# A graph layer kernel on one core: edges and node tiles taken from the last to the first, and three and two items a turn instead of two and three

## Chip, core and metric

One core of one Trainium2 chip. The metric is the device time of one execution in microseconds (us).

## What is computed

6250 nodes with 256 features, 100000 edges sorted by destination. The reference, cut to its flow:

```python
dst = (6250 * uniform((100000,)) ** 2.0)      # sorted; src is uniform
xn = layernorm(x)
# two graph layers; each: mean over the incoming edges of a node, then two matrices
mean = segment_sum(h[src], dst, 6250) / max(count, 1)
h = relu(mean @ W1l.T + b1 + xn @ W1r.T);  gnn = mean(h) @ W2l.T + b2 + h @ W2r.T
# linear attention over all nodes, layer norm, MLP with GELU, layer norm
mix = ln2(MLP(ln1(attention(xn) + xn)) + ln1(...))
x = x + gnn + mix
x = x + ffn(layernorm(x))        # 1024 hidden, one of 8 experts for each node
```

Because a destination is 6250 times the square of a uniform number, the low nodes have most of the edges: the nodes below n receive sqrt(n/6250) of them.

## The kernel before

**Tiles, superchunks, items.** Nodes lie in 49 tiles of 128. Edges are taken in 197 superchunks of 4 x 128 edges (the last is empty, the one ahead of it has 2 of its 4 chunks). For each chunk GpSimd (POOL) issues one indirect DMA (line L572) that gathers 128 rows of 512 f16 numbers into the buffer G, a ring of 4 superchunks. An item is a pair of a superchunk and a tile which it touches: as a superchunk at a tile's edge belongs to two, there are 197 + 48 = 245 items in a layer. For an item VectorE (DVE) builds a one-hot matrix S of 128 x 512 (L707) and TensorE (PE) multiplies it with the gathered rows and adds up in PSUM, with four matmuls (L1270) and in layer 1 four narrow ones that count (L1268). When an item is the last of its tile, every engine runs its part of `finish1` (layer 1) or `finish2` (layer 2). The finish is a pipeline over tiles: at the finish of tile t, PE does the transposes of t, the first matrices of t-1 and later matrices of t-2 (in layer 2 also t-3); three more finishes follow the last item of each layer.

**Order.** With s = 14/sqrt(t) superchunks in tile t (from the distribution: 196 x (sqrt((t+1)/49) - sqrt(t/49))), tile 0 has 28 superchunks, tile 10 has 4.4, tile 48 has 2.0. The work goes from tile 0 up.

**Stages of layer 1.** The stream of items is cut into turns, and each turn carries a part of other work. Stage A: 49 turns of `ITEMS_A` = 2 items; each turn computes keys, values and queries of one node tile and adds up the attention sums (L1327 is the accumulation at a turn's head). Stage B, the MLP stage: 49 turns of `ITEMS_B` = 3 items; each turn runs attention (L1351), layer norm and MLP (L1372 is its last matrix) of one node tile, in `turn_b`. Layer 2 has 49 turns of 5 items; its `finish2` holds the 256 x 1024 hidden layer and the gate logits. PE takes a turn's work in program order.

**What holds POOL.** The gathers of superchunk c wait until PE has done the items of superchunk c-4 (the ring). Layer 2 reads the table hh_d that the finishes of layer 1 store (L1093), so its first gather waits for all 49 stores. SyncE relays each landing to PE.

**Ahead of layer 1** SyncE loads x (L479 to L484), ScalarE normalizes the tiles, and SyncE stores them as xh_d (L511). **Between turns 2 and 3 of layer 2** (`SPLIT_AT` = 3) DVE splits the experts' bias into bf16 parts (L688 to L691). After layer 2 come the routing and 56 slots of expert matmuls.

Of the kernel before, what the change touches and what calls it, by code (L numbers as in the profile page):

```python
# [23 lines left out]
P = 128  # L24
# [4 lines left out]
SC = 4  # L29
# [10 lines left out]
ITEMS_A, ITEMS_B, ITEMS_2 = 2, 3, 5  # L40
# [118 lines left out]

def build(nc, x, srcL, dstL, dst_tail, w, out):  # L160
    with ExitStack() as ctx:
# [107 lines left out]
        xb = Gf[:, GROUP * C:2 * GROUP * C].rearrange("p (t c) -> p t c", c=C)  # L269
# [155 lines left out]
        def body_items(e, body, n, nu, first):  # L425
# [33 lines left out]
        def chunks(c):  # L459
            return range(c * SC, min((c + 1) * SC, CHUNKS))  # L460
# [9 lines left out]
        def _(e):  # L470
# [3 lines left out]
            for g in range(GROUP):  # L474
                if g == GROUP - 1:
                    e.wait_ge(p_setup, 1)
                lo_t, hi_t = g * GROUP, (g + 1) * GROUP
                if g < GROUP - 1:
                    e.dma_start(res[:, lo_t:hi_t, 0:C],  # L479
                                x[lo_t * P:hi_t * P, :].rearrange("(t p) c -> p t c", p=P)).then_inc(d_x[g], 32)  # L480
                else:
                    e.dma_start(res[:, lo_t:hi_t - 1, 0:C],
                                x[lo_t * P:(hi_t - 1) * P, :].rearrange("(t p) c -> p t c", p=P)).then_inc(d_x[g], 16)
                    e.dma_start(res[0:LAST_ROWS, hi_t - 1, 0:C], x[(hi_t - 1) * P:N, :]).then_inc(d_x[g], 16)  # L484
# [18 lines left out]
            for g in range(TILES // GROUP):  # L503
                for n, (a, b) in enumerate(STORED):
# [5 lines left out]
                    at = slice(g * (GROUP * P) + a * P, g * (GROUP * P) + b * P)  # L510
                    e.dma_start(xh_d[at, :].rearrange("(t p) c -> p t c", p=P), xhl[:, a:b, :]).then_inc(d_xst[n], 16)  # L511
# [5 lines left out]
            def relay(layer, c):  # L517
                e.wait_ge(d_g[c % RING], landed(layer, c))
# [21 lines left out]
        def _(e):  # L540
            e.memset(res[:, TILES - 1, :], 0.0).then_inc(p_setup, 1)
            e.iota(ii[:, 0:P], pattern=[[1, P]], base=0, channel_multiplier=0).then_inc(p_const, 1)
            e.iota(ii[:, P:P + 2], pattern=[[1, 2]], base=0, channel_multiplier=2).then_inc(p_const, 1)
            e.iota(ii[:, P + 2:P + 3], pattern=[[1, 1]], base=0, channel_multiplier=1).then_inc(p_const, 1)
            e.iota(ik[:], pattern=[[1, 2 * P]], base=0, channel_multiplier=0).then_inc(p_const, 1)
            e.iota(it[:], pattern=[[P, TILES]], base=0, channel_multiplier=1).then_inc(p_const, 1)
# [5 lines left out]
            for layer in range(2):  # L552
                table = (xh_d, hh_d)[layer]
                if layer == 0:
                    for u in range(len(STORED)):
                        e.wait_ge(d_xst[u], 16 * (TILES // GROUP))
# [6 lines left out]
                for c in range(SUPER):  # L563
                    r = c % RING
                    if c >= RING:
                        if r == 0:
                            word = e.value_load(free_words[0:1, c // RING - 1:c // RING], min_val=0, max_val=(1 << 24) - 1)
# [30 lines left out]
        def _(e):  # L598
# [34 lines left out]
            for j in range(2):  # L633
                step(e.tensor_scalar(cmp, klast, iof[:, P + j:P + j + 1], None, ALU.is_lt))
                step(e.tensor_reduce(ckc[:, j:j + 1], cmp, AX.X, ALU.add))
# [3 lines left out]
            step(e.tensor_copy(fw, last_t[:, :, 0]))  # L639
            for n in range(1, RING):  # L640
                step(e.scalar_tensor_tensor(fw, last_t[:, :, n], float(64 ** n), fw, ALU.mult, ALU.add))
# [3 lines left out]
            def moments(g):  # L645
                e.wait_ge(d_x[g], 32)
# [35 lines left out]
            step(e.tensor_scalar(tv[:], tf, float(P), None, ALU.mult))  # L682
# [16 lines left out]
            e.sem_inc(s_gb2, 1)  # L699

# [47 lines left out]
            for first, i in turns(e, TILES):  # L748
                items = body_items(e, i, 0, ITEMS_A, 0)
# [104 lines left out]
            def read_items(i):  # L854
                items = body_items(e, raw(i), 1, ITEMS_B, TILES * ITEMS_A)
# [41 lines left out]
            def turn2(i):  # L897
                items = body_items(e, i, 2, ITEMS_2, 0)
# [141 lines left out]
        def _(e):  # L1040
# [19 lines left out]
            for i in range(TILES):  # L1060
# [3 lines left out]
                if g:  # L1064
# [6 lines left out]
                    e.wait_ge(d_xst[stored], g * 16)  # L1071
# [13 lines left out]
            def finish1(t):  # L1085
# [5 lines left out]
                def store(t):  # L1091
                    VB1.wait(e, "hlo", t)
                    e.dma_start(hh_d[bass.ds(tile(e, t) * P, P), :], HL[:]).then_inc(d_h, 16)  # L1093
# [425 lines left out]
```

## Time and profile before

| | |
|---|---|
| time, median of 3 runs | 2630.78 us (2622.49 to 2632.07) |
| the profiled execution | 2629.55 us, of it 2627.7 us span |
| mean granted clock of TensorE | 0.874 |
| busy, share of span | PE 76%, POOL 63%, DVE 43%, ACT 21% |
| stretches (us) | setup to 85, layer 1 85 to 1186, layer 2 1186 to 2297, routing to 2346, experts to 2618 |

The profile is of one execution. "Busy" of POOL counts the time in which it writes the descriptors of a gather, not the 0.30 us between two of them. The clock is given in parts of 2.4 GHz: 0.50 is the level of 1.2 GHz, 1.00 that of 2.4 GHz, and a number between them is a mean over a stretch with both.

### The profile page before, as it was taken

The page shows a single profiled execution, that of the slowest core. Times are in us where ns is not written, and L with a number is a line of the kernel's source. Part 1 is how long each engine was busy: PE and PEld are TensorE (multiplying, and loading weights), DVE is VectorE, ACT ScalarE, POOL GpSimd, SP SyncE. Part 2 cuts the span into 40 slices and gives each one's busy share as a digit, 9 for nine tenths or more (in the row PEclk, how much of TensorE's full clock was granted, in tenths as well). Part 3 has the DMA queues.
Part 4 walks back from the last instruction along what each step waited for, and adds up shares of the span by engine and source line. Part 5 has one row for each costly group of instructions (what it writes and reads, how often), then busy time and mean ns, then how long its engine had stood idle before and what let it go on. Part 6 is the DMA issues. An engine that isn't in the chain of part 4 may idle for free.

```text
span 2627.7 us, 47147 instructions
## 1 busy us (share of the span) xinstructions
PE 1992.1 (76%) x9589; PEld 1199.0 (46%) x9590; DVE 1127.0 (43%) x3223; ACT 556.0 (21%) x1269; POOL 1667.3 (63%) x1721
## 2 busy tenths in 40 slices
PE   3566678878888888883344567778888898959998
PEld 1233445545555555551111234344444445548886
DVE  5422223347677777763212222334444444362221
ACT  6423333422222222220000001111122122201110
POOL 2677777777777666637777777777766665114442
PEclk9988889989999999995555778889999999879999
DMA  5534434444444443423334344444444444225551
GB/s 178 163 112 116 114 115 118 121 120 130 126 129 128 121 121 117 120 72 98 107 116 122 116 134 133 143 131 155 141 150 136 148 136 147 70 92 166 166 166 68
DMA packets 154313, 332.52 MB, mean 127 GB/s; under 512 B 34181, under 2 KB 88423, under 8 KB 154245
## 3 DMA queue, kind: packets, MB, share of 16 engines
q0 software_dynamic: 85824, 248.21, 32.3%
q10 hardware_dynamic: 42630, 58.35, 6.4%
q1 hardware_dynamic: 25794, 25.32, 3.1%
q14 instruction: 52, 0.43, 0.1%
q8 instruction: 13, 0.21, 0.0%
HBM read 273.97 MB, written 58.72 MB: 127 GB/s over the span
## 4 chain that ended last, share of the span: by engine, by line
PE 48%; POOL 17%; issue 16%; DMA 7%; DVE 4%; ACT 3%; DVEq 2%; ACTq 1%; POOLq 1%; SPq 1%
POOL G L572 17%; PE bank L456 16%; PE bank L1270 11%; PE bank L1469 7%; DMA G<-hh_d,edges 3%; PE bank L1457 2%; PE bank L1276 2%; PE bank L1408 2%; DMA mbuf<-qT_d 2%; PE bank L1372 2%; PE bank L1293 1%; PE bank L1297 1%; DMA G<-xh_d,edges 1%; PE bank L1351 1%; DVE S L707 1%
## 5 line engine op out<-in xcount | busy, mean ns | idle before, releaser
L572 POOL DMA_INDIRECT G<-hh_d,edges x782 | 755.1, 966 | 344.7 <-issue 224.3
L572 POOL DMA_INDIRECT G<-xh_d,edges x782 | 776.5, 993 | 294.4 <-issue 225.9
L1270 PE MATMUL bank<-G,S 128*128 x1960 | 618.5, 443 | 319.7 <-SPq L519 243.1
L707 DVE SCALAR_TENSOR_TENSOR S<-edges,tv,iota 128x512 f16<-128x512 f16 x490 | 344.4, 748 | 436.3 <-PE bank L1270 301.1
L1270 PEld LDWEIGHTS bank<-G,S 128*128 128x128 f16 x1960 | 208.2, 106 | 629.7 <-issue 491.9
L1268 PE MATMUL bank<-ones,S 128*128 128x1 f16 x980 | 166.3, 170 | 110.2 <-SPq L519 107.0
L456 PE MATMUL bank<-fw,x1T 128*128 128x512 f32 x392 | 196.9, 625 | 0.0
L1268 PEld LDWEIGHTS bank<-ones,S 128*128 128x128 f16 x980 | 95.6, 98 | 135.6 <-issue 106.9
L586 POOL DMA_INDIRECT out_dram<-G,node_s x56 | 57.0, 1018 | 146.8 <-DVE G L1021 144.1
L714 DVE TENSOR_SCALAR lo<-bank,RC 128x256 f32<-128x256 f32 x98 | 47.3, 483 | 219.8 <-PE bank L1270 218.1
L581 POOL DMA_INDIRECT res<-hx_d,node_g x56 | 53.9, 963 | 110.2 <-DVEq L1008 93.4
L456 PE MATMUL bank<-big,mbuf 128*128 128x512 f32 x196 | 116.1, 725 | 0.0
L1197 ACT ACTIVATE x1T<-bank 128x256 f32<-128x256 f32 x49 | 18.8, 383 | 439.3 <-PE bank L1276 439.3
L456 PEld LDWEIGHTS bank<-fwg,abuf 128*128 128x128 f32 x784 | 95.8, 193 | 24.0 <-issue 23.0
L1021 DVE SCALAR_TENSOR_TENSOR G<-bank,prob_s,res 128x256 f32<-128x256 f32 x56 | 27.1, 484 | 180.3 <-PE bank L1471 180.3
L1469 PE MATMUL bank<-big,abuf 128*128 x448 | 102.9, 383 | 0.0
L1211 ACT ACTIVATE mbuf<-bank 128x512 f32<-128x512 f32 x98 | 58.5, 597 | 207.5 <-PE bank L456 207.5
L1469 PE MATMUL bank<-big,mbuf 128*128 x448 | 101.4, 379 | 0.0
L456 PEld LDWEIGHTS bank<-fw,x1T 128*128 128x128 f32 x392 | 67.2, 191 | 70.6 <-issue 70.6
L456 PE MATMUL bank<-x1T,big 128*128 128x128 f32 x392 | 58.7, 294 | 44.0 <-ACT x1T L1160 44.0
L456 PE MATMUL bank<-fwg,abuf 128*128 128x8 f32 x784 | 91.3, 252 | 0.8 <-ACT abuf L1203 0.8
L1469 PEld LDWEIGHTS bank<-big,abuf 128*128 128x128 f32 x448 | 84.2, 193 | 10.6
(216 smaller groups left out, 2897.5 us busy)
## 6 DMA issues: line engine op xcount, KB each, us to landing
hx_d<-mbuf ACTq DMA_DIRECT2D x49, 512.0 KB
G<-xh_d,edges POOLq DMA_INDIRECT x782
G<-hh_d,edges POOLq DMA_INDIRECT x782
big<-in_fwd_dram SPq DMA_DIRECT2D x8, 1024.0 KB, 6.1
qT_d<-abuf ACTq DMA_DIRECT2D x49, 128.0 KB
hh_d<-HL ACTq DMA_DIRECT2D x49, 128.0 KB
mbuf<-qT_d ACTq DMA_DIRECT2D x49, 128.0 KB
hx_d<-res ACTq DMA_DIRECT2D x49, 128.0 KB
```

Of the source, the lines that this page charges most:

```text
L456: ins = eng.matmul(out_ap, a, b, start=(n == 0), stop=(n == len(pairs) - 1))
L572: e.indirect_dma_start(G[:, r, n % SC, :], None, table, bass.IndirectOffsetOnAxis(ap=srcx[:, n:n + 1], axis=0)).then_inc(d_g[r], 16)
L581: e.indirect_dma_start(RB[:, u, :], None, hx_d, bass.IndirectOffsetOnAxis(ap=node_g[:, i:i + 1], axis=0)).then_inc(d_rb[u], 16)
L586: e.indirect_dma_start(out, bass.IndirectOffsetOnAxis(ap=node_s[:, i:i + 1], axis=0), o_sb[:, u, :], None, bounds_check=N - 1, oob_is_err= ...
L707: VI.done(e.scalar_tensor_tensor(S[:, u, :, :], dst[:, bass.ds(c * SC, SC)].unsqueeze(2).to_broadcast([P, SC, P]), tv[:, bass.ds(k, 1)], i ...
L1211: AG2.done(e.activation(Hb[:, b * 512:b * 512 + 512], pb[4 + b][:], ACT.Gelu), f"g{b}")
L1268: e.matmul(CNT[:, 0:1], S[:, u, j, :], ones16[:, 0:1], start=False, stop=False, skip_group_check=True)
L1270: ins = e.matmul(AGG[:], S[:, u, j, :], G[:, bass.ds(slot, 1), j, :].rearrange("p a c -> p (a c)"), start=False, stop=False, skip_group_ch ...
L1276: ins = e.transpose(bank[:, off + h * P:off + (h + 1) * P], a[:, h * P:(h + 1) * P], ident[:])
L1372: ins = e.matmul(o, a, b, start=(n == 0), stop=(n == len(out2) - 1), skip_group_check=True)
L1408: ins = e.transpose((CNT, B7)[b][:, q * P:(q + 1) * P], Hb[:, (b * 4 + q) * P:(b * 4 + q + 1) * P], ident[:])
L1469: e.matmul(acc, (HT, HT2)[u % 2][:, j, :], wd[:, j, bass.ds(ex, 1), :].rearrange("p a c -> p (a c)"), start=(j == 0), stop=False)
```

## The change

Chunks, superchunks and tiles are counted from the end. Loop index t now stands for the rows of node tile 48 - t; all tables of items are built for the reversed order. Since the first two superchunks are now the padded ones, POOL gathers nothing for the first and two chunks for the second, and a part of G is cleared at the start. Reversing rows needs one DMA for each tile where one DMA had moved several: 49 loads of x and 49 stores of xh_d. Stage A has 3 items a turn, stage B 2. Layer 2 keeps its 5 items a turn, and `SPLIT_AT` stays 3.

```diff
-ITEMS_A, ITEMS_B, ITEMS_2 = 2, 3, 5
+ITEMS_A, ITEMS_B, ITEMS_2 = 3, 2, 5
...
+def rows(t):
+
+    return slice((TILES - 1 - t) * P, (TILES - t) * P)
...
         def chunks(c):
-            return range(c * SC, min((c + 1) * SC, CHUNKS))
+
+            first = (SUPER - 1 - c) * SC
+            return range(min(first, CHUNKS), min(first + SC, CHUNKS))
...
-                if g < GROUP - 1:
-                    e.dma_start(res[:, lo_t:hi_t, 0:C],
-                                x[lo_t * P:hi_t * P, :].rearrange("(t p) c -> p t c", p=P)).then_inc(d_x[g], 32)
...
+                for t in (*range(g * GROUP + 1, (g + 1) * GROUP), g * GROUP):
+                    if t > 0:
+                        e.dma_start(res[:, t, :], x[rows(t), :]).then_inc(d_x[g], 16)
...
-                    e.dma_start(xh_d[at, :].rearrange("(t p) c -> p t c", p=P), xhl[:, a:b, :]).then_inc(d_xst[n], 16)
+                    for u in range(a, b):
+                        e.dma_start(xh_d[rows(g * GROUP + u), :], xhl[:, u, :]).then_inc(d_xst[n], 16)
...
-                out.append((k, t, within(e, (k - t) & 255, SUPER - 1), last))
+                c = t + (SUPER - 1 - k) if natural else k - t
+                out.append((k, t, within(e, c & 255, SUPER - 1), last))
...
             for first, i in turns(e, TILES):
-                items = body_items(e, i, 0, ITEMS_A, 0)
+                items = body_items(e, i, 0, ITEMS_A, 0, True)
```

What the change moves on SyncE's queue ahead of layer 1 (res is the tile of x in the core, xh_d the table in memory, ck_d and tv the table of items). Before:

```order
L479 DMA res<-in_x_dram 128x7x256 x6
L482 DMA res<-in_x_dram 128x6x256
L484 DMA res<-in_x_dram 106x256
L487 DMA ck_d<-ckc 128x2
L489 DMA tv<-ck_d 128x256
L492 DMA edges<-in_srcL_dram 128x788
L511 DMA xh_d<-G 128x2x512 x2
L511 DMA xh_d<-G 128x3x512
```

And now (its lines have other numbers):

```order
L486 DMA res<-in_x_dram 128x256 x6
L489 DMA res<-in_x_dram 106x256
L486 DMA res<-in_x_dram 128x256 x42
L492 DMA ck_d<-ckc 128x2
L494 DMA tv<-ck_d 128x256
L497 DMA edges<-in_srcL_dram 128x788
L516 DMA xh_d<-G 128x512 x49
```

Eight loads became 49 and 21 stores became 49, each of one tile; their place in the queue is the same.

On DVE, the head of the first turn of stage B (S is the one-hot matrix of one item; L808 on is the attention's division and layer norm). Before:

```order
L707 REGISTER_ALU x3
L707 ISA
L707 SCALAR_TENSOR_TENSOR S<-edges,tv,iota 128x512
L707 REGISTER_ALU x5
L707 ISA
L707 SCALAR_TENSOR_TENSOR S<-edges,tv,iota 128x512
L707 REGISTER_ALU x5
L707 ISA
L707 SCALAR_TENSOR_TENSOR S<-edges,tv,iota 128x512
L808 TENSOR_SCALAR mbuf<-bank 128x8
L811 RECIPROCAL mbuf<-mbuf 128x8
```

And now:

```order
L717 REGISTER_ALU x3
L717 ISA
L717 SCALAR_TENSOR_TENSOR S<-edges,tv,iota 128x512
L717 REGISTER_ALU x2
L717 ISA
L717 REGISTER_ALU
L717 ISA
L717 SCALAR_TENSOR_TENSOR S<-edges,tv,iota 128x512
L818 TENSOR_SCALAR mbuf<-bank 128x8
L821 RECIPROCAL mbuf<-mbuf 128x8
```

One S has left each turn of stage B; it stands in a turn of stage A, which has three of them. PE's items have moved in the same way.

## Rows read from the trace of the kernel before

**Rows 1.** By stretch: busy PE, PEld, DVE, ACT, POOL; clock; DMA; GB/s

```profile
85.00:600.00 515.00, 379.24 (x1877) 223.22 (x1878) 174.37 (x412) 174.39 (x393) 387.43 (x390) 0.87 0.42 122
...
880.00:1150.00 270.00, 234.43 (x1403) 151.11 (x1401) 197.66 (x634) 64.66 (x187) 179.69 (x182) 0.99 0.41 119
...
1930.00:2250.00 320.00, 286.42 (x1295) 157.11 (x1293) 142.82 (x432) 68.00 (x134) 202.44 (x210) 0.94 0.46 143
```

**Rows 2.** POOL's waits, 85 to 880 us: us in total, times, longest

```profile
POOL G L572 <- PE bank L1270: 22.2, 28, 3.9
```

**Rows 3.** POOL's waits, 880 to 1186 us

```profile
POOL G L572 <- PE bank L1270: 40.5, 20, 5.5
...
POOL G L572 <- DMA hh_d<-HL: 34.9, 1, 34.9
```

**Rows 4.** POOL's waits, 1186 to 1930 us

```profile
POOL G L572 <- PE bank L1270: 24.1, 34, 4.4
```

**Rows 5.** POOL's waits, 1930 to 2251 us

```profile
POOL G L572 <- PE bank L1270: 61.3, 30, 6.0
```

**Rows 6.** POOL's timeline at the layers' ends: start, duration, [idle before]

```profile
1149.56 1.01 POOL L572 DMA_INDIRECT G<-xh_d,edges  x1 [0.30 <-issue]
...
1185.51 0.94 POOL L572 DMA_INDIRECT G<-hh_d,edges  x1 [34.93 <-DMA hh_d<-HL]
...
1186.76 0.95 POOL L572 DMA_INDIRECT G<-hh_d,edges  x1 [0.31 <-issue]
...
2249.07 1.30 POOL L572 DMA_INDIRECT G<-hh_d,edges  x1 [0.30 <-issue]
```

**Rows 7.** PE's timeline in stage B, about 650 to 670 us

```profile
650.69 1.02 PE L1372 MATMUL bank<-big,mbuf 128*128 128x256 f32 x4
...
659.26 1.10 PE L1372 MATMUL bank<-big,mbuf 128*128 128x256 f32 x4
...
664.75 1.07 PE L1293 MATMUL bank<-w,xTs 128*128 128x256 f32 x4
...
669.64 0.38 PE L1270 MATMUL bank<-G,S 128*128 x1
```

**Rows 8.** How many tiles finish in stage A: DVE L725, 85 to 592 us

```profile
L725 DVE TENSOR_SCALAR cntv<-bank x11: 147/158/159, 242.6 to 584.8; 128x1 f32<-128x1 f32 x11
```

**Rows 9.** PE's timeline in stage A, one turn

```profile
514.85 0.61 PE L1327 MATMUL bank<-mbuf,abuf 128*128 128x129 f32 x4
...
517.90 0.17 PE L1268 MATMUL bank<-ones,S 128*128 128x1 f16 x1
...
519.83 0.61 PE L1327 MATMUL bank<-mbuf,abuf 128*128 128x129 f32 x4
```

**Rows 10.** PE's timeline: layer 1's last item, layer 2's end

```profile
1170.20 0.38 PE L1270 MATMUL bank<-G,S 128*128 x1
...
2262.14 1.03 PE L1270 MATMUL bank<-G,S 128*128 x4 [0.28 <-issue]
...
2296.19 0.18 PE L456 MATMUL bank<-bias,ones 3*128 3x8 bf16 x1
```

**Rows 11.** PE's timeline: an item early in layer 2

```profile
1203.58 1.88 PE L1270 MATMUL bank<-G,S 128*128 x4 [3.74 <-SPq L519]
```

**Rows 12.** DVE's timeline: heads of two turns late in layer 2

```profile
2097.05 3.40 DVE L707 SCALAR_TENSOR_TENSOR S<-edges,tv,iota 128x512 f16<-128x512 f16 x5 [2.06 <-PE bank L1270]
...
2122.63 3.40 DVE L707 SCALAR_TENSOR_TENSOR S<-edges,tv,iota 128x512 f16<-128x512 f16 x5 [1.52 <-issue]
```

**Rows 13.** DVE's timeline: the split of the experts' bias

```profile
1242.36 0.81 DVE L688 CAST w2r<-big 3x1024 bf16<-3x1024 f32 x1 [0.63 <-issue]
...
1251.29 0.68 DVE L691 CAST w<-big 3x1024 bf16<-3x1024 f32 x1
```

**Rows 14.** SyncE's stores L511: ns min/median/max; then us to landing

```profile
L511 SPq DMA_DIRECT2D xh_d<-G x21: 359/360/487, 27.1 to 81.6; - x21
...
DMA to landing us min/median/max: 2.1/2.5/5.8
```

More of the change, by code:

```diff
@@ L517, in relay @@
             def relay(layer, c):
-                e.wait_ge(d_g[c % RING], landed(layer, c))
+                if landed(layer, c):
+                    e.wait_ge(d_g[c % RING], landed(layer, c))
                 e.sem_inc(s_ready, 1)
@@ L633, in _ @@
             for j in range(2):
[L634 to L635 removed]
+                step(e.tensor_scalar(cmp[:, 0:SUPER - 1], klast[:, 0:SUPER - 1], iof[:, P + j:P + j + 1], None, ALU.is_ge))
+                step(e.tensor_reduce(ckc[:, j:j + 1], cmp[:, 0:SUPER - 1], AX.X, ALU.add))
             e.sem_inc(s_ck, 1)
             last_t = tlf[0:1, 0:RING * TILES].rearrange("p (g r) -> p g r", r=RING)
[L639 removed]
+            step(e.tensor_scalar(fw, last_t[:, :, RING - 1], -1.0, float((TILES - 1) * sum(64 ** n for n in range(RING))),
+                                 ALU.mult, ALU.add))
             for n in range(1, RING):
[L641 removed]
+                step(e.scalar_tensor_tensor(fw, last_t[:, :, RING - 1 - n], -float(64 ** n), fw, ALU.mult, ALU.add))
             step(e.tensor_copy(free_words[:], fw))
@@ L699, in _ @@
             e.sem_inc(s_gb2, 1)
+            step(e.memset(xnS, 0.0))
             def one_hots(items, layer):
@@ L897, in turn2 @@
             def turn2(i):
-                items = body_items(e, i, 2, ITEMS_2, 0)
+                items = body_items(e, i, 2, ITEMS_2, 0, True)
                 one_hots(items, 1)
@@ L1092, in store @@
                     VB1.wait(e, "hlo", t)
-                    e.dma_start(hh_d[bass.ds(tile(e, t) * P, P), :], HL[:]).then_inc(d_h, 16)
+                    at = rows(t).start if isinstance(t, int) else within(e, (TILES - 1 + t.less) * P - t.base * P, (TILES - 1) * P)
+                    e.dma_start(hh_d[bass.ds(at, P), :], HL[:]).then_inc(d_h, 16)
                 def meanT(t):
@@ L1135, in _, with load_b, next_loads @@
             e.wait_ge(d_q, OPENED + 16 * TILES)
-            def load_b(i, last=False):
-                at = i if isinstance(i, int) else within(e, raw(i), TILES - 1 if last else TILES - 2)
-                if last:
+            def load_b(i):
+                if isinstance(i, int) and i == 0:
                     e.dma_start(xnS[0:LAST_ROWS, :], x[(TILES - 1) * P:N, :]).then_inc(d_lx, 16)
                 else:
-                    e.dma_start(xnS, x[bass.ds(at * P, P), :]).then_inc(d_lx, 16)
-                e.dma_start(qS, qT_d[bass.ds(at * P, P), :].rearrange("p (h t) -> p h t", h=CH)).then_inc(d_lq, 16)
+                    at = rows(i).start if isinstance(i, int) else within(e, (TILES - 1 + i.less) * P - i.base * P, (TILES - 2) * P)
+                    e.dma_start(xnS, x[bass.ds(at, P), :]).then_inc(d_lx, 16)
+                q = i * P if isinstance(i, int) else within(e, raw(i), TILES - 1) * P
+                e.dma_start(qS, qT_d[bass.ds(q, P), :].rearrange("p (h t) -> p h t", h=CH)).then_inc(d_lq, 16)
             load_b(0)
-            def next_loads(i, last=False):
+            def next_loads(i):
                 VD.wait(e, "s", i)
                 PMt.wait(e, "t", i)
-                load_b(i + 1, last)
+                load_b(i + 1)
             def turn_b(i, stage):
```

44 lines of the change are left out of this document (20 added, 24 removed).

## Prediction

> **What bounds the kernel now.** I read the busy time by stretch first, then POOL's waits, then the timelines of POOL, PE and DVE at the places that the waits name. Through both layers POOL issues 782 gathers, and two gathers start 1.25 us apart when nothing holds it (1185.51 and 1186.76) [rows 6]. So 782 of them take 978 us, and a superchunk of four takes 5.0 us. Layer 1's gathers run from 85 to 1150.6 us, layer 2's from 1185.5 to 2250.4 [rows 6]: 1065 us each. POOL's pace is therefore the floor of either layer, and what can be won above it is what POOL waits. Each recorded wait holds the ordinary 0.30 us gap [rows 6], which I take off.
>
> - Layer 1, 85 to 880 us: 22.2 - 28 x 0.30 = 13.8 us [rows 2]; 880 to 1186: 40.5 - 20 x 0.30 = 34.5 us [rows 3]. Together 48.
> - Layer 2, up to 1930 us: 24.1 - 34 x 0.30 = 13.9 us [rows 4]; then 61.3 - 30 x 0.30 = 52.3 us [rows 5]. Together 66.
> - Between the layers 34.9 us [rows 3].
>
> All of the waits within a layer are for PE (L1270). They crowd where tiles are small: from 880 to 1150 us PE is busy 234 of 270 us, from 1930 to 2250 it is 286 of 320 [rows 1]. There each tile brings a finish for only two superchunks of gathers. So before the change each layer is POOL's in its first part and PE's in its last.
>
> **Step 1, stage B in layer 1.** A turn of stage B without a finish is 650.69 to 659.26, 8.57 us with 3 items. The next turn gets from its head to the end of its first item in 664.75 - 659.26 = 5.49 us, so an item costs (8.57 - 5.49) / 2 = 1.54 and the MLP's part 3.95. A finish is 664.75 to 669.64, 4.9 us [rows 7]. A tile of s superchunks has s + 1 items, so before it costs PE (s + 1) x 8.57 / 3 + 4.9 = 7.8 + 2.86 s against POOL's 5.0 s. With s = 14 / sqrt(t) PE is slower from s = 3.6 down, that is from tile 15 to 48. At s = 2.0 the lag is 3.5 us a tile, on average some 1.6; 33 tiles give 53 us. The ring lets PE fall some 3 superchunks behind, 15 us, ahead of a POOL wait: 38 us are left. The trace has 34.5, so the sum is of the right size.
>
> After, stage B has the other end of the tiles. Stage A finished 10 or 11 tiles in its 98 items (11 by 592 us) [rows 8]; by the same count the 147 items of the new stage A hold 39 tiles and 108 superchunks, and the 98 items of the new stage B hold 10 tiles (of s = 4.4 to 28) and 88. A turn of 2 items costs PE 3.95 + 2 x 1.54 = 7.0, a tile 3.5 x (s + 1) + 4.9 = 8.4 + 3.5 s against 5.0 s: slower than POOL only at s below 5.6, tiles 10 to 7, with a lag of 1.8 falling to 0, some 4 us, which the ring covers. POOL needs 88 x 5.0 / 49 = 9.0 us a turn, PE 7.0 and a fifth of a finish, 8.0.
>
> **Step 2, stage A.** Its turn adds 514.85 to 517.90, 3.05 us, to the items, and two items take 1.93 (517.90 to 519.83) [rows 9]. The item was 0.97 here and 1.54 in stage B; three items cost between 2.9 and 4.6. In the middle, 3.8, a turn is 6.9 and a tile 2.3 x (s + 1) + 4.9 = 7.2 + 2.3 s. PE is slower below s = 2.7, from tile 27 on: 1.8 us a tile at the end, 0.9 on average for 21 tiles, 19. The first three tiles carry only the first parts of the finish, which takes some 4 off. The ring's 15 covers this nearly. With items at 0.97 nothing is left, at 1.54 some 10 us. DVE's third S (0.7 us of the 3.40 for five [rows 12]) has cover in PE's 4.9 us of finish.
>
> I take 14 us of POOL's waits for all of layer 1, which is what the first 795 us show now [rows 2]: **-34 us** (-46 to -15).
>
> **Step 3, between the layers.** The last gather ends at 1150.57 [rows 6], but the last item at about 1170.4 [rows 10], since PE is three superchunks behind; then the drain of three finishes and the store takes 15.1 us to 1185.51. After, the last tile has 28 superchunks and PE has caught up. An item early in layer 2, where POOL leads, starts 2.6 us after its last gather (1203.58 [rows 11], with the twelfth gather ending near 1185.51 + 12 x 1.25 + 0.5 for three slow ones = 1201) and takes 1.0 to 1.9. So 35 becomes 2.6 + 1.9 + 15.1 = 20 us: **-15 us** (-17 to -8; the drain at a lower clock is the worse end).
>
> **Step 4, layer 2.** The turns are the same 5 items; only their order is reversed. Late in the layer a turn with two finishes takes 25.6 us (2097.05 to 2122.63 [rows 12]), 12.8 a tile, where POOL needs 10.1. This lag now stands at the start. It neither grows nor shrinks by being moved, and the ring's 15 us are given once in either order. Four things differ.
> - The split of the experts' bias holds DVE from 1242.36 to 1251.97, 9.6 us [rows 13]. PE had nothing to do then but wait for gathers. Now turn 2 is in the dense part, PE's next S is behind the split, and the cover is gone: +9.6.
> - The first three tiles have light finishes and so do not lag: 3 x (12.8 - 10.1) = -8.
> - The first items start at the lower clock (1.88 us against 1.03 for an item [rows 10, 11]), some +3.
> - The end: the last item is done 12.8 us after the last gather (2250.37 to 2263.17), after it is 2.6 + 1.9: -8. The drain then takes 33.0 us (to 2296.37) [rows 6, 10]. It starts at the lower clock now, and the first stretch costs some 4 more: +4.
>
> Together **+1 us** (-12 to +20).
>
> **Step 5, ahead of layer 1.** The loads of x go from 8 DMAs to 49, the stores from 21 to 49. A store takes 0.36 us to issue and lands in 2.1 to 5.8 [rows 14]. Forty-nine issues are 18 us, spread over the same bytes. The stores are issued beside ScalarE's normalization, and only the last group ends the stage, with two issues more, 0.7 us. **+1 us** (0 to +10). The clearing of G on POOL and of the x buffer on DVE lie in idle time. Routing and experts stay as they are, since the 56 slots do.
>
> **Sum.** -34 - 15 + 1 + 1 = -47. The profiled execution took 2629.55 us, 1.85 outside its span, and the median of the runs is 2630.78, 0.05% more. 2629.6 - 47 = 2582.6, so I say 2582 us.
>
> **The clock, weighed.** Stage A before has turns in which PE waits for gathers each time, and its mean granted clock is 0.87, against 0.99 from 880 to 1150 us [rows 1]. It falls to the lower level in some of these waits, and POOL's waits stay at 13.8 us all the same [rows 2]. The Trainium skill (TensorE: Matmul & The Clock Gate, HAM oscillation) describes a kernel whose TensorE waits for a DMA in every step and therefore starts every step at the lower clock. By that rule the new stage B, where PE waits for POOL in each turn, would run wholly at 1.2 GHz, 49 x (14.4 - 9.0) = 265 us more than the sum (the first rival's turn), 2847 us; the trace agrees in part only, with its 0.87.
>
> **Rivals.**
> - *The clock makes stage B PE's own* (slower). An item at the lower level costs 1.88 against 1.03 [rows 10, 11], 1.8 times. Such a turn of stage B would take 8.0 x 1.8 = 14.4 us against POOL's 9.0. Break-even for the whole change is 47 / 49 = 1.0 us more a turn, a turn of 10.0: that is where 31% of the turns run wholly at the lower level. With half of them a turn is 11.2, the stage 108 us longer, the time 2690; a third gives 2637. For it: the 0.87 of stage A. Against it: PE that is late no longer waits, and stays at the higher level. Chance 0.07.
> - *Layer 2 pays for its new order.* The dense part comes while the ring is empty and S, the split and the clock come together; each of the four items at its bad end gives +20 instead of +1, or more where SyncE's and DVE's waits stack: 2601 to 2610. For it: PE waits for S at the head of such turns already. Chance 0.17.
> - *Stage A takes the waits over.* If its items cost as in stage B and the turns with two finishes scatter, POOL waits 35 us in layer 1 instead of 14: 2603. Chance 0.10.
> - *No gain*: POOL's waits move and the drains run at the lower clock, and only little of step 3 is left, 2620 or more. Chance 0.05.
> - The forecast itself, 2565 to 2600, has 0.58. Better than that, with layer 2's split hidden in the ring, has 0.03.
>
> **How the numbers follow.** About 0.5%, 13 us, is what a measurement of this kernel can tell from no change. All cases but the clock's and most of the "no gain" case are faster than 2618: 0.87. Same 0.05, slower 0.08. The bounds of the terms give 2629.6 - 46 - 17 - 12 + 0 = 2555 on one side. On the other the layer 2 and stage A cases added reach 2615. The range of 8 in 10 is 2560 to 2614.
>
> **What would show it.** POOL's waits for PE in layer 1 near 14 us, with few of them after the middle. POOL's wait for hh_d near 20 us. In layer 2 the waits for PE at the start of the layer, and from its middle on hardly any. The bias split followed by a wait of PE for S. The last item within 5 us of layer 2's last gather. Turns of stage A near 11 us, of stage B near 9. It is wrong if stage B's turns are above 10 us, or if POOL waits more than 80 us for PE in layer 2.

## The result, and the profile after

The changed kernel took 2610.8 us (median of 10 runs, 2605.4 to 2617.5), the kernel before 2628.0 us on the same chip: 0.9939 of it, 95% interval 0.9924 to 0.9954. It is 0.6% faster, some 17 us where 47 were forecast. Its profiled execution took 2611.14 us, with a span of 2609.3. The changed kernel ran a second time among the experiments, again beside the kernel before (label changed_again): 0.9940 (0.9926 to 0.9953), with a span of 2601.5. Both profiled executions stand in the table, since the difference between them shows how far one profile can be trusted. Differences are taken from the unrounded times.

| stretch | forecast | first profile | second profile |
|---|---|---|---|
| start of the first gather | +1 | 88.50 - 85.48 = +3.0 | +2.5 |
| layer 1, first gather to the end of the last | -34 | 1049.2 - 1065.1 = -15.9 | 1043.3: -21.8 |
| POOL's wait for hh_d | -15 | 19.94 - 34.93 = -15.0 | -16.1 |
| layer 2, first gather to the end of the last | +5 | 1083.5 - 1064.9 = +18.6 | 1082.7: +17.8 |
| end of the last gather to the end of the span | -4 | 368.2 - 377.3 = -9.2 | -8.7 |
| sum (span) | -47 | -18.4 | -26.2 |

POOL's timeline of the changed kernel at the ends of the layers (start, duration, idle before); it answers to [rows 6]:

```profile
88.50 1.14 POOL L580 DMA_INDIRECT G<-xh_d,edges  x1 [5.67 <-DMA xh_d<-G]
...
1136.76 0.94 POOL L580 DMA_INDIRECT G<-xh_d,edges  x1 [0.30 <-issue]
...
1157.64 0.94 POOL L580 DMA_INDIRECT G<-hh_d,edges  x1 [19.94 <-DMA hh_d<-HL]
...
2240.21 0.94 POOL L580 DMA_INDIRECT G<-hh_d,edges  x1 [0.30 <-issue]
```

POOL's waits for PE in the changed kernel (us in total, times, longest), for 85 to 640 us, 640 to 950, 950 to 1158, 1158 to 1530 and 1530 to 2242; they answer to [rows 2 to 5]:

```profile
POOL G L580 <- PE bank L1280: 19.7, 41, 4.2
...
POOL G L580 <- PE bank L1280: 33.1, 19, 7.0
...
POOL G L580 <- PE bank L1280: 4.1, 11, 1.0
...
POOL G L580 <- PE bank L1280: 68.9, 21, 11.8
...
POOL G L580 <- PE bank L1280: 27.6, 35, 4.5
```

Less 0.30 us each, the waits in layer 1 are 7.4 + 27.4 + 0.8 = 35.6 us, where the kernel before had 48 and the forecast 14. They have moved from the layer's end to the stretch behind its middle, the first part of the MLP stage (stage B). In layer 2 they are 62.6 + 17.1 = 79.7 us against 66, and have moved from the end to the start.

The stretches of the changed kernel (us; busy PE, PEld, DVE, ACT, POOL; clock; DMA; GB/s), for stage A, stage B and the two parts of layer 2; they answer to [rows 1]:

```profile
85.00:640.00 555.00, 473.43 (x2615) 286.45 (x2616) 248.04 (x577) 201.34 (x479) 416.99 (x418) 0.96 0.42 125
675.00:1132.00 457.00, 357.49 (x2030) 233.86 (x2030) 331.19 (x1108) 97.11 (x271) 328.37 (x336) 0.90 0.44 126
1158.00:1530.00 372.00, 308.97 (x1327) 166.99 (x1327) 173.36 (x497) 69.72 (x139) 235.94 (x241) 0.89 0.42 130
1530.00:2242.00 712.00, 448.84 (x1676) 223.06 (x1676) 212.59 (x535) 72.99 (x141) 527.78 (x542) 0.75 0.43 131
```

In stage B PE is busy for 357 of 457 us, 7.5 us a turn: the work that the forecast counted for it (8.0 with its part of a finish) is about there. Yet POOL waited for PE, which wasn't busy. DVE's timeline in stage B of the changed kernel shows why. These are the heads of two turns without a finish (S) and, between them, the operations that begin behind a gap, with the last of the chain (L855):

```profile
708.56 1.50 DVE L717 SCALAR_TENSOR_TENSOR S<-edges,tv,iota 128x512 f16<-128x512 f16 x2 [0.66 <-issue]
...
711.09 0.18 DVE L814 BATCH_NORM_AGGREGATE lnt<-lnt 128x2 f32<-128x6 f32 x1 [0.30 <-DVE lnt L810]
...
712.27 0.48 DVE L829 SCALAR_TENSOR_TENSOR m_s<-mbuf,rstd,m_t 128x256 f32<-128x256 f32 x1 [0.24 <-DVE m_t L823]
...
713.48 0.18 DVE L838 BATCH_NORM_AGGREGATE lnt<-lnt 128x2 f32<-128x6 f32 x1 [0.27 <-DVE lnt L831]
714.27 0.17 DVE L406 TENSOR_SCALAR lnt<-lnt 128x2 f32<-128x2 f32 x1 [0.60 <-DVE lnt L838]
...
716.55 0.48 DVE L855 SCALAR_TENSOR_TENSOR m_t<-mbuf,lnt,big 128x256 f32<-128x256 f32 x1
717.68 1.50 DVE L717 SCALAR_TENSOR_TENSOR S<-edges,tv,iota 128x512 f16<-128x512 f16 x2 [0.65 <-issue]
```

The turn is 717.68 - 708.56 = 9.12 us. Every idle gap of DVE in it (0.30, 0.24, 0.27, 0.60, 0.65) is either behind an operation of DVE itself or "issue" (the engine waited for nothing that the profile shows); none is a wait for PE. The two layer norms of a turn form one chain, and nine of its steps work on two columns each (nine from 714.27, some 0.2 us apart).

The boundary of the stages, the head of stage B's last turn, and the split of the experts' bias, on DVE, PE and POOL of the changed kernel (they answer to [rows 13]):

```profile
672.66 1.41 DVE L717 SCALAR_TENSOR_TENSOR S<-edges,tv,iota 128x512 f16<-128x512 f16 x2 [1.08 <-issue]
...
679.09 0.94 POOL L580 DMA_INDIRECT G<-xh_d,edges  x1 [6.98 <-PE bank L1280]
...
1132.38 1.50 DVE L717 SCALAR_TENSOR_TENSOR S<-edges,tv,iota 128x512 f16<-128x512 f16 x2 [0.62 <-issue]
...
1217.87 0.68 DVE L697 CAST w2r<-big 3x1024 bf16<-3x1024 f32 x1 [0.59 <-issue]
...
1228.89 2.23 DVE L717 SCALAR_TENSOR_TENSOR S<-edges,tv,iota 128x512 f16<-128x512 f16 x3 [1.54 <-issue]
...
1229.88 1.46 PE L1280 MATMUL bank<-G,S 128*128 x3 [10.74 <-DVE S L717]
...
1243.70 0.94 POOL L580 DMA_INDIRECT G<-hh_d,edges  x1 [11.77 <-PE bank L1280]
```

From the head of stage B's first turn to that of its last, 48 turns take 1132.38 - 672.66 = 459.7 us, 9.6 us each.

The split stands where the forecast put it, PE waits 10.7 us for S behind it, and POOL's longest wait, 11.8 us, follows.

### The profile page after: what moved, and what is told of

Read it like the earlier page. It is cut to its first block, busy times and chain, and to the rows that moved or that the text cites. A ratio compares the mean times of both kernels' runs of the same rounds, so it can differ in the third digit from the quotient of the medians.

```text
span 2609.3 us, 48033 instructions
## 1 busy us (share of the span) xinstructions
PE 1982.8 (76%) x9589; PEld 1206.7 (46%) x9590; DVE 1144.5 (44%) x3224; ACT 557.3 (21%) x1269; POOL 1673.1 (64%) x1722
## 4 chain that ended last, share of the span: by engine, by line
PE 51%; issue 14%; POOL 10%; DVE 9%; DMA 7%; DVEq 4%; ACT 2%; SPq 1%; POOLq 1%; ACTq 0%
PE bank L463 19%; PE bank L1280 12%; POOL G L580 10%; PE bank L1479 7%; DMA G<-hh_d,edges 4%; PE bank L1467 2%; DMA G<-xh_d,edges 2%; PE bank L1418 2%; PE bank L1286 2%; PE bank L1307 2%; PE bank L1303 2%; DVEq L717 1%; DVEq L433 1%; DVE S L717 1%; SPq L486 1%
## 5 line engine op out<-in xcount | busy, mean ns | idle before, releaser
L580 POOL DMA_INDIRECT G<-hh_d,edges x782 | 764.1, 977 | 339.4 <-issue 222.9
L717 DVE SCALAR_TENSOR_TENSOR S<-edges,tv,iota 128x512 f16<-128x512 f16 x490 | 364.7, 753 | 385.8 <-PE bank L1280 243.7
L463 PE MATMUL bank<-x1T,big 128*128 128x128 f32 x392 | 68.1, 327 | 46.3 <-ACT x1T L1172 44.3
L463 PE MATMUL bank<-big,mbuf 128*128 128x512 f32 x196 | 96.5, 616 | 0.0
```

Of the source, the lines that this page charges most:

```text
L463: ins = eng.matmul(out_ap, a, b, start=(n == 0), stop=(n == len(pairs) - 1))
L580: e.indirect_dma_start(G[:, r, n % SC, :], None, table, bass.IndirectOffsetOnAxis(ap=srcx[:, n:n + 1], axis=0)).then_inc(d_g[r], 16)
L717: VI.done(e.scalar_tensor_tensor(S[:, u, :, :], dst[:, bass.ds(c * SC, SC)].unsqueeze(2).to_broadcast([P, SC, P]), tv[:, bass.ds(k, 1)], i ...
```

## The experiments

Three theories of stage B were on record. D: DVE's own chain sets the turn. P: PE's work sets it, as predicted. Q: the load of the next queries, for which PE waits in stage B (L1361, [rows 7] have the stage), sets it. Ratios are to the kernel before on the same chip, with a 95% interval.

**The numbers of items.** The reversal alone, both orders with other rotas:

```diff
-ITEMS_A, ITEMS_B, ITEMS_2 = 3, 2, 5
+ITEMS_A, ITEMS_B, ITEMS_2 = 2, 3, 5      # new_order_23, the reversal alone
+ITEMS_A, ITEMS_B, ITEMS_2 = 4, 1, 5      # new_order_41
```

and 3, 2 set in the kernel before (old_order_32), the tiles still from first to last.

> The changed kernel with the old split, two items a turn in stage A and three in stage B: the reversal alone. Stage A: 98 items, 28 finishes, 70 superchunks; PE needs 49 x (3.05 + 2 x 1.25) + 28 x 4.9 = 409 us, POOL 350. Stage B: 127 superchunks, POOL 636 us, PE and DVE both less. Layer 1 near 1045 to 1055 us by both theories; the wait for hh_d stays at 20 us. The time is 2605 to 2620, about that of the changed kernel: the two splits share the lag out differently, but neither removes it.

Measured: 2623.6 us, 1.0003 (0.9992 to 1.0015).

> The kernel before, with only the items of the stages exchanged: three a turn in stage A, two in stage B, order from the first tile on. Theory D (DVE's own work holds a turn of stage B at about 9.1 us with two items, plus some 3 us for each tile that finishes): stage A takes 147 items with about 20 finishes at POOL's pace, 126 superchunks x 5.0 = 630 us; stage B takes 98 items with 29 finishes, 49 x 9.1 + 29 x 3 = 535 us. Layer 1 near 1160 us against 1065, the time near 2725. Theory P (PE's items set the turn, 7.0 us and 4.9 for a finish, as in the prediction): stage B 485 us, the time near 2675. Either way slower than before: the 3/2 split alone is no gain.

Measured: 2700.3 us, 1.0312 (1.0294 to 1.0331), halfway between D's 2725 and P's 2675. The kernel before took 2621.8 us beside it.

> The changed kernel with four items a turn in stage A and one in stage B. Theory D: a turn of stage B takes 9.1 - 0.75 = 8.4 us whatever POOL does, so 49 turns take 412 us and some more for 3 finishes, for 46 superchunks that POOL could gather in 230; stage A has 151 superchunks, 755 us. Layer 1 near 1165 us against 1049, the time near 2725. Theory P: a turn of stage B takes 3.95 + 1.54 = 5.5 us, 270 us in all; the time near 2600.

Measured: 2727.4 us, 1.0401 (1.0382 to 1.0420).

Neither half of the change gains anything alone. The reversal by itself is no change (its time was expected a little lower), and the other rota by itself loses 82 us. The profile says why they need each other. Finishes of a tile (L735, in the kernel before L725) in stage B: of the changed kernel, from 675 to 1132 us, and of old_order_32, from 735 to 1240 us:

```profile
L735 DVE TENSOR_SCALAR cntv<-bank 128x1 f32<-128x1 f32 x9 | 1.3, 148 | 1.5 <-PE bank L1280 1.5
```

```profile
L725 DVE TENSOR_SCALAR cntv<-bank 128x1 f32<-128x1 f32 x29 | 4.4, 152 | 17.6 <-PE bank L1270 17.5
```

Reversed, stage B holds 9 finishes where it would hold 29, and more gathers, so POOL needs 9.0 us a turn. With 2 items in the old order POOL waits 136.7 us there. In the other direction, two items a turn are too few for stage A of the new order, which has 28 finishes by its end at 491 us: POOL's waits of new_order_23 up to there are 39.4 us in 29 (19.7 in 41 with three items, up to 640 us).

The turn itself is to be read from the heads of DVE's S. Of new_order_41 (1 item), new_order_23 (3 items) and the kernel before (3 items), turns without a finish:

```profile
964.64 0.75 DVE L717 SCALAR_TENSOR_TENSOR S<-edges,tv,iota 128x512 f16<-128x512 f16 x1 [0.60 <-issue]
972.67 0.75 DVE L717 SCALAR_TENSOR_TENSOR S<-edges,tv,iota 128x512 f16<-128x512 f16 x1 [0.61 <-issue]
```

```profile
872.63 2.22 DVE L717 SCALAR_TENSOR_TENSOR S<-edges,tv,iota 128x512 f16<-128x512 f16 x3 [1.08 <-issue]
882.44 2.23 DVE L717 SCALAR_TENSOR_TENSOR S<-edges,tv,iota 128x512 f16<-128x512 f16 x3 [0.77 <-PE bank L1280]
```

```profile
727.61 2.08 DVE L707 SCALAR_TENSOR_TENSOR S<-edges,tv,iota 128x512 f16<-128x512 f16 x3 [0.35 <-issue]
737.12 2.08 DVE L707 SCALAR_TENSOR_TENSOR S<-edges,tv,iota 128x512 f16<-128x512 f16 x3 [0.53 <-issue]
```

One item 8.0 us, two 9.0 to 9.1, three 9.8 (9.5 before): some 7.2 us that no number of items removes, and 0.9 an item, of which 0.75 is its S. By the prediction's working it was 3.95 and 1.54, so 5.5, 7.0 and 8.6. That speaks against P. With one item in stage B a turn is 8.0 us for half of the gathering, hence the 4% of new_order_41, at D's 2725 and far from P's 2600.

The 9.8 against 9.5 for the same three items shows that DVE's turn has itself become longer with the change, and the difference is larger with two. Two turn heads without a finish of old_order_32, which has two items and the old code:

```profile
911.70 1.41 DVE L707 SCALAR_TENSOR_TENSOR S<-edges,tv,iota 128x512 f16<-128x512 f16 x2 [0.55 <-issue]
920.30 1.41 DVE L707 SCALAR_TENSOR_TENSOR S<-edges,tv,iota 128x512 f16<-128x512 f16 x2 [0.55 <-issue]
```

They are 8.6 us apart, not 9.0 to 9.1, which is also why D's time for this run was too high. Part of the difference is at the heads: two S take 1.41 us there and 1.50 in the changed kernel, and five of them in layer 2 take 3.40 [rows 12] and 3.80. The changed kernel has other register instructions between its S, which compute the reversed index; that these are the reason was not tested.

**A shorter chain (short_chain).** In stage B the steps that refine 1/sqrt are left out:

```diff
+            if n == 2:
+                for name in ("a1", "b1", "y1", "a2", "b2", "c2", "y2"):
+                    line.skip(eng, p + name)
+                return
```

The layer norms of stage B are then only roughly scaled.

> The changed kernel; in the MLP stage the two Newton steps of the reciprocal square root are left out (seven small DVE operations a turn, L409 to L416, replaced by semaphore increments), so its layer norms are scaled only roughly. Theory D: a turn of stage B is about 1.0 us shorter, 8.1 us, so that POOL's 9.0 sets it: POOL's waits for PE between 640 and 950 us fall from 27 to about 10 us, the time is near 2596. Theory P, and theory Q (the late load of the queries holds PE, 63 us of PE's waits in stage B): DVE's chain does not matter, the waits stay at 27, the time is 2611 within 4.

Measured: 2591.1 us, 0.9890 (0.9873 to 0.9908). DVE in a turn of it:

```profile
772.45 1.49 DVE L721 SCALAR_TENSOR_TENSOR S<-edges,tv,iota 128x512 f16<-128x512 f16 x2 [0.70 <-issue]
...
778.37 0.17 DVE L407 TENSOR_SCALAR lnt<-lnt 128x2 int32<-128x2 int32 x1
779.26 0.41 DVE L856 TENSOR_SCALAR mbuf<-m_s,lnt 128x256 f32<-128x256 f32 x1 [0.72 <-DVE lnt L407]
...
780.74 1.52 DVE L721 SCALAR_TENSOR_TENSOR S<-edges,tv,iota 128x512 f16<-128x512 f16 x2 [0.68 <-issue]
```

The turn fell to 8.29 us. Seven steps of 0.2 us are gone, and one gap of 0.72 us has come, between an operation and the one that reads its result. From the first head of stage B to the last, 48 turns take 440.9 us (666.75 to 1107.65) where they took 459.7, and POOL's waits for PE in layer 1, less 0.30 us each, are 14.7 us: what the forecast had for the changed kernel. This is D's, with about the time it gave; P and Q expected no change.

**The same work, its gaps filled (fill_gaps).** The statistics of the MLP's output stood at the head of the turn, with 0.30 us of waiting behind them. They are put into gaps that the other norm leaves, with the wait for ScalarE's part that goes ahead of them:

```diff
-                step("st2", mo(lambda: e.bn_stats(lnt[:, 22:28], m_o)))      # ahead of "den"
-                after("st2")
...
-                step("ag2", mo(lambda: e.bn_aggr(lnt[:, 2:4], lnt[:, 22:28])))
...
                 step("tz", ...)
...
+                step("st2", mo(lambda: e.bn_stats(lnt[:, 22:28], m_o)))
                 after("tz")
                 step("s", ...)
                 step("st1", at(lambda: e.bn_stats(lnt[:, 16:22], m_s[:])))
...
+                after("st2")
...
+                step("ag2", mo(lambda: e.bn_aggr(lnt[:, 2:4], lnt[:, 22:28])))
                 after("st1")
```

> The changed kernel with VectorE's statistics of the MLP output (0.42 and 0.18 us, and 0.30 to 0.54 us of idle time behind the first) taken from the head of the turn of the MLP stage and put into two gaps of its chain (0.24 us ahead of the sum m_s, 0.27 us ahead of the aggregate). All the work is still done. Theory D: each turn without a finish falls from 9.0 to about 8.3 us, as it did (8.3) where the Newton steps were left out; layer 1's gathers are about 20 us shorter and the time 2590 to 2598 us (0.986 to 0.989 of the kernel before). Theory P (PE's turn sets the stage) and theory Q (the query load sets it): 2608 to 2613 us.

Measured: 2593.5 us, 0.9871 (0.9855 to 0.9886), some 18 us under the changed kernel. DVE in a turn of it:

```profile
889.63 1.55 DVE L717 SCALAR_TENSOR_TENSOR S<-edges,tv,iota 128x512 f16<-128x512 f16 x2 [0.65 <-issue]
...
892.26 0.42 DVE L821 BATCH_NORM_STATS2 lnt<-mbuf 128x6 f32<-128x256 f32 x1
892.60 0.48 DVE L825 SCALAR_TENSOR_TENSOR m_s<-mbuf,rstd,m_t 128x256 f32<-128x256 f32 x1
...
898.19 1.50 DVE L717 SCALAR_TENSOR_TENSOR S<-edges,tv,iota 128x512 f16<-128x512 f16 x2 [0.64 <-issue]
```

Turns of 8.3 to 8.6 us with all the work done, and the gap ahead of m_s gone. That is the cleanest evidence for D. The 48 turns of stage B take 444.9 us (671.89 to 1116.77), against 459.7 and 458.2 in the two profiles of the changed kernel, and layer 1's gathers 1037.3 us, against 1049.2 and 1043.3.

**The query load issued earlier (early_q).**

```diff
+            def next_q(i):
+                PMt.wait(e, "t", i)
+                load_q(i + 1)
...
-                PMt.wait(e, "t", i)
...
+                        next_q(i)          # ahead of the finishes, in place of behind them
                 items = body_items(e, raw(i), 1, ITEMS_B, TILES * ITEMS_A) if stage <= 2 else []
                 finishes(items[0:1])
```

> The changed kernel with the load of the next tile's queries in the MLP stage issued as soon as the attention matmuls have read the buffer, ahead of the gelu and the finishing work in the queue of ScalarE that issues it, rather than behind them. Theory D (VectorE's own serial chain of about 7.2 us plus 0.9 us for each item sets the turn of that stage, 9.0 us with two items): the turns stay at 9.0 and 11.2 us and the time at 2611, within 4 us; PE's waits for the load shrink, and the same time goes to other waits. Theory Q (PE's 29.6 us of added waits for the query load set it): turns near 8.4 us, the gathers of layer 1 about 15 us shorter, about 2596 us.

Measured: 2597.7 us, 0.9901 (0.9887 to 0.9915). PE's waits for the load, of the changed kernel and of early_q:

```profile
PE bank L1361 <- DMA mbuf<-qT_d: 32.7, 23, 6.8
```

```profile
PE bank L1372 <- DMA mbuf<-qT_d: 5.9, 1, 5.9
```

and two turn heads of early_q:

```profile
1026.72 1.50 DVE L717 SCALAR_TENSOR_TENSOR S<-edges,tv,iota 128x512 f16<-128x512 f16 x2 [0.65 <-issue]
1035.82 1.50 DVE L717 SCALAR_TENSOR_TENSOR S<-edges,tv,iota 128x512 f16<-128x512 f16 x2 [0.65 <-issue]
```

The turn stayed at 9.10 us although PE's wait had gone, which is D's; Q's 8.4 us fell. The time, though, came where Q had put it, some 10 us under the changed kernel, where D allowed 4. The profiles show 2.4 to 3.9 us of that in stage B: its 48 turns take 455.8 us (667.24 to 1123.02), against 459.7 and 458.2. There are a few turns in which DVE does wait for PE or ScalarE, 14.4 us in the stage of the changed kernel (675 to 1132 us), and 6.9 in early_q. Where the rest is I did not find. A single profile is a poor measure of it: that of early_q is 4 us above the median of its runs, the second of the changed kernel is the fastest of six (2603.3, median 2608.2).

**The split later (late_split), and both edits together (late_split_fill).**

```diff
-SPLIT_AT = 3
+SPLIT_AT = 24
...
-            EVERY = SUPER // NE // RING * RING
+            START, EVERY = 100, 11
...
-                k, left = divmod(c + 1, EVERY)
+                k, left = divmod(c + 1 - START, EVERY)
```

> The changed kernel with the split of the expert weights (SPLIT_AT) moved from tile 3 of layer 2 to tile 24, among the light tiles, and the weight loads that feed it moved behind it. In the changed kernel PE waits 10.7 us for S at the split and POOL 11.8 us for PE's bank behind it. If the split is what took 10 of the 18.7 us that layer 2's gathers lost, the stall of the first 240 gathers of layer 2 falls from 63.6 to about 53 us and the time is about 2600 us, 10 under the changed kernel (0.990 of the kernel before). Rival: the dense tiles at the start of layer 2 are PE's own bound whatever stands there, and POOL waits elsewhere for the same time: 2608 to 2613 us.

Measured: 2607.9 us, 0.9929 (0.9914 to 0.9943). POOL's waits from 1148 to 1530 us:

```profile
POOL G L580 <- PE bank L1280: 60.5, 20, 6.1
```

The wait of 11.8 us is gone (the longest is 6.1), and the layer's gathers take 1076.9 us against 1082.7 in the second profile: 6 us, not 10, since the wait behind the split comes back in part at its new place (PE waits 10.19 us for S at 1660.99). In the time only 1 in 1000 is left of it, within the intervals: 2607.9 us lies with the rival's 2608 to 2613, not with the 2600 expected, so a gain in time is not shown.

> The late split and the filled gaps together in the changed kernel. The two places lie in different layers, so the gains should add: about 10 us from the split and 15 to 20 from VectorE's chain, 2580 to 2588 us (0.982 to 0.985 of the kernel before). Rival: with the program shorter in one place POOL waits more in another, and only the larger of the two gains is left: 2592 us or more.

Measured: 2587.9 us, 0.9853 (0.9838 to 0.9867), against 0.9871 with the gaps alone. The forecast of 2580 to 2588 held at its upper end.

**The last four: the changed kernel again, the filled gaps in the old order, all three edits, and one transfer per tile.**

> The changed kernel as it is, beside the others of this call. Two runs whose layer 1 is the same code as its own (the changed kernel's own profile and the late split) had layer 1's gathers at 1049.2 and 1043.2 us, so a difference of 6 us there can come without an edit. If the 10 us that the early query load gained beside the first measurement of the changed kernel are for a good part of that kind, this run lies at 0.990 to 0.993 of the kernel before and its layer-1 gathers near 1043 us; if the early load gained all of it, this run stands at 0.994 and 1049 us again.

Measured: 2608.2 us, 0.9940 (0.9926 to 0.9953), layer 1's gathers 1043.3 us. The expectation had both numbers going the same way, and they did not: 6 us of layer 1 come and go between executions of one program, and the median does not follow one profile. The 6 us lie in stage A (570.9 us from its first head to stage B's, then 564.5), which neither early_q nor fill_gaps touches. A difference of the medians, such as early_q's, is therefore not of that kind.

> The kernel before (tiles from first to last, two and three items) with the gaps of VectorE's chain filled as in the changed kernel. Its turns of the MLP stage are 9.5 us, and 11.9 us with a finish, which nearly every second turn has. Theory D holds for it too: turns of about 8.8 and 11.2 us, layer 1's gathers 20 to 30 us shorter than 1065, ratio 0.988 to 0.992. If VectorE's chain bounds only the changed kernel's two-item turns, and a turn of three items is PE's own (7.0 us for two items and 1.5 us for the third), the time stays that of the kernel before, ratio 0.998 to 1.002.

Measured: 2620.5 us, 0.9986 (0.9975 to 0.9996): 4 us, where theory D was put at 20 to 30. So D doesn't carry over to the old order as I had written it. Turns without a finish did fall, from 9.5 to 9.0 us. Most turns with one did not: from 1034 us on they take 12.1 to 13.5 us in either kernel. One such turn of the kernel before (its finish, then a head 12 us later), and one of old_fill:

```profile
1033.92 2.08 DVE L707 SCALAR_TENSOR_TENSOR S<-edges,tv,iota 128x512 f16<-128x512 f16 x3 [0.56 <-PE bank L1270]
...
1039.25 0.16 DVE L725 TENSOR_SCALAR cntv<-bank 128x1 f32<-128x1 f32 x1 [0.25 <-PE bank L1270]
```

```profile
1027.58 2.08 DVE L707 SCALAR_TENSOR_TENSOR S<-edges,tv,iota 128x512 f16<-128x512 f16 x3 [0.53 <-PE bank L1270]
...
1032.85 0.16 DVE L725 TENSOR_SCALAR cntv<-bank 128x1 f32<-128x1 f32 x1 [0.83 <-PE bank L1270]
...
1039.80 2.08 DVE L707 SCALAR_TENSOR_TENSOR S<-edges,tv,iota 128x512 f16<-128x512 f16 x3 [0.55 <-PE bank L1270]
```

The time saved ahead of the finish (0.6 us) is waited there for PE's sums of the three items (0.25 becomes 0.83), and the turn stays at 12.1 to 12.2 us. With 38 finishes and three items, chain and PE take turns, and a shorter chain waits for PE. In the new order a finish waits for nothing of that kind (1.5 us in all nine of them, above).

> The changed kernel with the filled gaps, the late split and the early query load together. Filled gaps and late split measured 0.9853 of the kernel before. With VectorE's chain shorter PE waits again for the query load (17.1 us between 640 and 900 us), so the early load should be worth a little more here than where the chain hid it: 3 to 8 us, 0.982 to 0.984, the fastest of all. If VectorE's chain still hides the load: 0.985.

Measured: 2587.1 us, 0.9856 (0.9835 to 0.9878), the same as without the early load (0.9853). On top of the filled gaps the load is worth nothing that shows.

> The kernel before with one transfer per tile in the setup, 49 loads and 49 stores as the changed kernel has them, in place of 8 loads and the grouped stores. The first gather started at 85.5 us before and at 88.5 us in the changed kernel. If the number of transfers is what cost these 3 us, the first gather is near 88.5 us here and the time 3 us longer (1.001); if it is the order of the tiles or the cleared buffer, it stays near 85.5 us and 1.000.

Measured: 2628.2 us, 1.0017 (1.0004 to 1.0029). The first gather of it:

```profile
88.95 1.14 POOL L570 DMA_INDIRECT G<-xh_d,edges  x1 [5.69 <-DMA xh_d<-G]
```

So 49 loads and 49 stores in place of 8 and 21 cost the 3 us ahead of layer 1 (88.95 - 85.48 = 3.5), with no reversal in the kernel.

The fastest version is late_split_fill: 37.6 us (1.5%) under the kernel before, and some 23 under the changed kernel, with all the work done.

## Why the prediction was wrong, step by step

The direction and the range (2560 to 2614) held, and so did the way in which the waits move between the layers and in layer 2. In layer 1 it did not: "few of them after the middle" was forecast, and 28 of 35.6 us stand there. The size did not hold either: 17 us for 47. Of the 29 us that are missing in the first profile, steps 1 and 4 lost 18 and 14 in the layers, step 5 2, and the end of layer 2 gave 5 back. Both signs by which the prediction would have been wrong were just missed: turns of stage B above 10 us (9.6), and waits for PE above 80 us in layer 2 (79.7).

- **Step 1, stage B: this is the step that failed.** It took PE's matmuls for the turn ("a turn of 2 items costs PE 3.95 + 2 x 1.54 = 7.0", 8.0 with its part of a finish, against POOL's 9.0). PE's work was sized well: 7.5 us a turn. But the turn is DVE's, 9.0 to 9.1 us without a finish and 11.2 with one, 9.6 on average (672.66 to 1132.38 in 48 turns). So it is not 1.0 us shorter than POOL's 9.0 but 0.6 longer, 28 us over the stage, and POOL's waits for PE there are 27.4 + 0.8 us. The split of 8.57 us into 3.95 and 1.54 came from one turn of PE [rows 7], between marks that float within the turn. The heads of S on DVE give 9.5 for the same three items. short_chain, fill_gaps and new_order_41 show that the chain sets it. Nor did the step count what the changed code adds to DVE, some 0.4 us a turn: at old_order_32's 8.6 and 11.0 us the 39 turns without a finish and 9 with one would average 9.05, about POOL's pace (an estimate; no run has the new order with the old code). And of the 15.9 us that layer 1 did gain, 3 are not waits: its gathers themselves took that much less.
- **The ring as a cover, in the same step.** "A lag of some 4 us, which the ring covers": the boundary of the stages uses up the ring first. PE's last work of stage A, DVE's copies of its sums (from 668.18) and the first S, at 672.66, leave POOL waiting 6.98 us at 679. No term of the sum had it; the kernel before has no wait over 3.5 us in that place (550 to 600 us).
- **Step 2, stage A.** A turn was to be near 11 us; it is 11.65 on average (101.73 to 672.66 in 49 turns). The forecast took every gather for 0.95 us; over layer 1 they take 33 us more in all, which is a part of the difference and no less in the kernel before (36). POOL's waits up to 640 us are 7.4 us, inside the "nothing" to 10 us given. This held, and the rival that put 35 us of waits in layer 1 (2603 us) had the right number, 35.6, in the wrong place: 27 of them stand in stage B.
- **Step 3, between the layers**, -15: measured -15.0 and -16.1. Right, and by its own mechanism (the last item is no longer three superchunks behind).
- **Step 4, layer 2.** The forecast for the gathers was +4.6, measured +18.6: POOL's waits for PE grew by 13.5 us (66.2 to 79.7), the gathers themselves by 9.0, and its idle time of other kinds fell by 3.8. The split was right in place and size in the trace (10.7 us for 9.6), though moving it gave back 6, not 10. Two terms of the sum failed here. The gain of 8 us for the first three light finishes doesn't show: the waits of the first 372 us are 62.6 us, where the last 320 of the kernel before had 52.3 [rows 5], and the split makes up that difference alone. And the gathers themselves became slower (last section), 9 us that no term named. The rival in which layer 2 pays for its new order had +20 for the whole step; it measured 18.6 - 9.2 = +9.4. At the end of the layer the step was too careful: -9.2 against -4. The drain takes the same time as before (33.6 us to PE's last matmul at 2278.76, 33.2 before), so the 4 us for a lower clock did not come. The last item is done 4.05 us after the last gather, as forecast.
- **Step 5, the setup.** +1 forecast, +3.0 measured and shown by old_tile_dmas (+3.5). "Two issues more" in the last group was too few; the stage pays for the number of transfers.
- **The clock.** The rival by which stage B would run at 1.2 GHz (2690 us with half of the turns, 2847 with all) did not happen. Stage B has a granted clock of 0.90 and its turns are not PE's. In the second part of layer 2, where PE waits for gathers in nearly every turn, the clock is 0.75, so there it is at the lower of its two levels for about half of the time, and POOL waits only 17.1 us in 712. The Trainium skill (TensorE: Matmul & The Clock Gate, HAM oscillation) has that pattern, work, a wait for a DMA, and a start at the lower clock. The trace agrees on the clock. What the lower level cost is at most POOL's 17.1 us here, since POOL sets the pace in that part.

What would have warned me: DVE was busy 198 of 270 us late in layer 1 [rows 1], and in turns without a finish its gaps in stage B of the kernel before are nearly all "issue" and waits for itself, as after. (In turns with one it waits for PE, 57.3 us in 28 of its 38 finishes, so the reading of PE was not wrong for those.) I looked only at the engine for which POOL was recorded to wait. The Trainium skill (VectorE: DVE Perf Modes, The TRN2 errata) says that a VectorE instruction on SBUF pays a fixed extra time, so that many small ones cost more than one large one. The trace agrees: operations on two columns take 0.16 to 0.18 us and start 0.2 us apart, where the one on 256 columns takes 0.41. By the Trainium skill's rule (VectorE: DVE Perf Modes, Rules for kernel authors) to minimize the number of operations short_chain should gain, and it did (0.9890). But fill_gaps, with the same number, gained as much (0.9871).

## What to carry to other kernels

Read the period of a loop from the same operation in successive turns on each engine, not from one engine's busy time: an engine whose gaps are all waits for itself sets the turn, though another is recorded as waited for, and though it is not the busiest. A cost per item and a fixed cost are told apart by a change in the number of items, not by dividing one turn. When a long serial chain bounds a loop, look first for independent operations of the same engine that can fill the chain's gaps; it cost nothing here and gained as much as leaving work out. Look also at what the other engine does in the same turns: in the old order, where PE takes over in most of them, the same edit gained 4 us.

## What was not expected of the hardware

Gathers undisturbed take 0.94 to 0.95 us on POOL, some of them 1.15 to 1.35. One place in layer 2 of the changed kernel, with DVE's S beside it:

```profile
2009.11 0.95 POOL L580 DMA_INDIRECT G<-hh_d,edges  x1 [0.30 <-issue]
2009.40 3.80 DVE L717 SCALAR_TENSOR_TENSOR S<-edges,tv,iota 128x512 f16<-128x512 f16 x5 [2.25 <-issue]
2010.37 1.35 POOL L580 DMA_INDIRECT G<-hh_d,edges  x1 [0.30 <-issue]
```

Over layer 2 the 782 gathers take 755.1 us in the kernel before and 764.1 in the changed one, 966 and 977 ns on average, and it goes with the order of the tiles: 754.5 to 755.8 us in the four profiles of the old order, 761.7 to 764.1 in the ten of the new one. In the changed kernel the 195 gathers that overlap an S take 0.107 us above 0.95 on average, and the others nothing; before it is 0.072 us for 178. The Trainium skill (GPSIMD Engine Reference, Key points) says that GpSimd shares its SBUF interfaces with VectorE and is disturbed by VectorE instructions with two SBUF inputs. S reads several tiles of SBUF, and the trace agrees as a coincidence in time. No run here separates S from the gathers, so the cause stays open, and with it why an overlap costs more in the new order. In layer 1, where the changed kernel's gathers are 3 us quicker in all, the order has no such effect. The heads of five S take longer in layer 2 since the change (3.40 and 3.80 us), which no run separates either.

Left open too are the 6 us or more of early_q that no profile shows.
